# Closed-form entmax in a router, and the expert weights' sums moved from VectorE to GpSimd

### What is the reference?

```python
def entmax_bisect(X, alpha=1.5, n_iter=25):
    Xs = X * (alpha - 1.0)
    tau_lo = max(Xs) - 1.0;  tau_hi = max(Xs) - (1.0 / d) ** (alpha - 1.0)
    dm = tau_hi - tau_lo
    for _ in range(n_iter):
        dm = dm * 0.5
        tau_m = tau_lo + dm
        f_m = sum(maximum(Xs - tau_m, 0.0) ** 2) - 1.0
        tau_lo = where(f_m * f_lo >= 0.0, tau_m, tau_lo)
    p = maximum(Xs - tau_m, 0.0) ** 2
    return p / sum(p)

gates = entmax_bisect(xt @ Wr + br)          # (tokens, 8)
gates = where(gates > 1e-9, gates, 0.0)
h = relu(einsum('td,edf->etf', xt, W1) + b1)  # D = 256, F = 1024
y = einsum('etf,efd->etd', h, W2) + b2
out = einsum('etd,te->td', y, gates)
x = layernorm(x + out)                        # 8 sequences of 512 tokens
```

### Which lines change?

In the router, bisection is replaced by a closed form: with z the logits less their maximum, `margin` holds all 8x8 differences, an expert is in the support when the sum of squares of the margins above it is under 4, and the threshold follows from the mean and spread of the support and one square root, a power on GpSimd. It is done in three pieces, in steps -1, 0 and 1 of the first pair and in steps 18, 21 and 25 for each later one. The first pair's gates are there earlier, so the first expert is gated like the others, and the ungated path goes. The weight sums move into GpSimd's stream, in every step ahead of the hidden low halves (behind the addition of an expert where there is one).

```diff
@@ GpSimd @@
+            def sum_weights(q):
+                s = q % RAWS
+                ...
+                pool.wait_ge(raw_loaded[s], (q // RAWS + 1) * 2 * DMA)
+                if q >= RAWS:
+                    pool.wait_ge(w_split, q - RAWS + 1)
+                nc.gpsimd.tensor_tensor(out=raw[:, s, 8 * P:10 * P]..., in0=part(0)..., in1=raw[:, s, P:3 * P]...,
+                                        op=ALU.subtract).then_inc(w_summed, 1)
+                pool.wait_ge(w_summed, 3 * q + 1)
+                nc.gpsimd.tensor_tensor(out=part(10), in0=part(9), in1=part(1), op=ALU.subtract).then_inc(w_summed, 1)
+                pool.wait_ge(w_summed, 3 * q + 2)
+                nc.gpsimd.tensor_tensor(out=part(11), in0=part(3), in1=part(10), op=ALU.add).then_inc(w_summed, 1)
-            def add_first(j):
-                ...
+            def root(p):
+                pool.wait_ge(disc_ready, p + 1)
+                nc.gpsimd.tensor_tensor(out=tau[:, 5, :], in0=tau[:, 4, :], in1=neg_half..., op=ALU.pow).then_inc(root_ready, 1)
+            for q in range(2):
+                sum_weights(q)
             for t in range(2):
                 inverse_root(t)
-            for m in range(7):
+            for m in range(4):
+                low_t(0, m)
+            sum_weights(2)
+            for m in range(4, 7):
                 low_t(0, m)
             for w in range(-1, QUADS):
                 ...
-                if FP * 2 <= w < FP * 3:
-                    add_first(w % FP)
-                if w >= FP * 2:
+                if w == 1:
+                    root(0)
+                if w >= 0 and p + 1 < PAIRS and i == 24:
+                    root(p + 1)
+                if w >= FP:
                     add_expert(w // FP - 1, w % FP)
+                if w + 4 < QPP:
+                    sum_weights(w + 4)
                 if w + 1 < QUADS:
                     for k in (C11, C22, C21):
                         low_hidden(w + 1, k)
@@ VectorE @@
-            def sum_weights(q):
-                ...
-            def open_scores(p): ...
-            def bisect(n): ...            # 5 operations, 25 times a pair
+            def compare_scores(p):        # step -1; 18 of the pair before
+                # score = logits + br; top = max; score -= top
+                # margin = score_i - score_j  (128 x 512); margin = max(margin, 0) * margin
+            def find_support(p):          # step 0; 21: 12 operations, 11 of them small
+                ...
+            def close_gates(p):           # step 1; 25
+                dve.wait_ge(root_ready, p + 1)
+                ...                       # 7 small operations, then the gates
...
-                elif more:
-                    bisect(steps + 1)
-                if w + 4 < QPP:
-                    sum_weights(w + 4)
...
@@ gate_out @@
-                if n:
-                    if n > 1:
-                        dve.wait_ge(acc_added, added(n - 1, j))
-                    ...
-                else:
-                    nc.vector.tensor_scalar(t_sum[:, j, :], out_bank(j), b2_col(e, j % 2), None, ALU.add).then_inc(out_gated, 1)
+                if n:
+                    dve.wait_ge(acc_added, added(n - 1, j))
+                dve.wait_ge(gate_loaded[n % 2], (n // 2 + 1) * DMA)
+                ...
@@ TensorE, SyncE, ScalarE @@
-                    if w == CLOSED:       # 6
+                    if w == 1:
                         transpose_gates(0)
-                    if p and i == 0:
-                        transpose_gates(p)
+                    if p + 1 < PAIRS and i == 26:
+                        transpose_gates(p + 1)
```

More of the change, by code:

```diff
@@ L27 @@
 EPS = 1e-5
-NITER = 25
 THRESH = 1e-9
@@ L1114, in expert_mixture @@
         gate_bc = [sb(f"gate_bc{s}", [P, 2 * S]) for s in range(2)]
-        gate_first = sb("gate_first", [P, 2 * S])
         hid_hi, hid_lo = (sb(f"hid_{n}", [P, 4, S], F32R) for n in ("hi", "lo"))
@@ L1125, in expert_mixture @@
         work = sb("work", [P, NB, E])
-        tau = sb("tau", [P, 4, NB])
+        tau = sb("tau", [P, 6, NB])
+        margin = sb("margin", [P, NB, E, E])
         gates = sb("gates", [P, E, NB])
@@ L1148, in expert_mixture @@
         var_ready, rstd_ready, z_ready = sem("m_var"), sem("m_rstd_s"), sem("m_z_ready")
-        gates_ready, first_loaded, first_added = (sem(n) for n in ("gates_ready", "first_loaded", "first_added"))
+        gates_ready, disc_ready, root_ready = (sem(n) for n in ("gates_ready", "disc_ready", "root_ready"))
         dve_done = sem("m_dve_done")
@@ L1158, in added @@
         def added(n, j):
-            return 4 * (n - 1) + j + 1
+            return 4 * n + j + 1
         def x_moments(p, t):
@@ L1188, in summed, with gate_step @@
             return 6 * q - 1 + place if q else place - (place > 2)
[L1190 to L1193, removed]
+        def gate_step(w):
+            if w < FP:
+                return 0, {-1: "compare", 0: "support", 1: "close"}.get(w)
+            p, i = w // QPP + 1, w % QPP
+            return (p, {18: "compare", 21: "support", 25: "close"}.get(i)) if p < PAIRS else (p, None)
         block = ctx.enter_context(nc.Block())
@@ L1224, in load_gate @@
                 sp.wait_ge(gates_stored, (p + 1) * DMA)
-                if n >= 3:
+                if n >= 2:
                     sp.wait_ge(out_gated, 4 * (n - 1))
-                dst, done = (gate_bc[n % 2], gate_loaded[n % 2]) if n else (gate_first, first_loaded)
-                sp.dma_start(dst[:, :], gate_rows[p:p + 1, e * 2 * S:(e + 1) * 2 * S].to_broadcast([P, 2 * S])).then_inc(done, DMA)
+                sp.dma_start(gate_bc[n % 2][:, :], gate_rows[p:p + 1, e * 2 * S:(e + 1) * 2 * S].to_broadcast([P, 2 * S])
+                             ).then_inc(gate_loaded[n % 2], DMA)
             def store_gates(p):
@@ L1274, in _ @@
                         load_x(p + 1)
-                    if w == CLOSED + 1:
+                    if w == 2:
                         store_gates(0)
-                        load_gate(0, 1)
                         load_gate(0, 0)
-                    if p and i == 1:
-                        store_gates(p)
-                    if i % FP == 1 and (p or i > CLOSED + 1):
+                    if i == 27 and p + 1 < PAIRS:
+                        store_gates(p + 1)
+                    if i % FP == 1 and w > 2:
                         load_gate(p, i // FP)
@@ L1301, in _, with part @@
                                     base=0, pattern=[[-1, P]], channel_multiplier=1).then_inc(ident_ready, 1)
+            def sum_weights(q):
+                s = q % RAWS
+                def part(n):
+                    return raw[:, s, n * P:(n + 1) * P]
+                pool.wait_ge(raw_loaded[s], (q // RAWS + 1) * 2 * DMA)
+                if q >= RAWS:
+                    pool.wait_ge(w_split, q - RAWS + 1)
+                nc.gpsimd.tensor_tensor(out=raw[:, s, 8 * P:10 * P].rearrange("p (n c) -> p n c", n=2),
+                                        in0=part(0).unsqueeze(1).to_broadcast([P, 2, P]),
+                                        in1=raw[:, s, P:3 * P].rearrange("p (n c) -> p n c", n=2),
+                                        op=ALU.subtract).then_inc(w_summed, 1)
[3 more added lines that the diff above has]
+                nc.gpsimd.tensor_tensor(out=part(11), in0=part(3), in1=part(10), op=ALU.add).then_inc(w_summed, 1)
             def inverse_root(n):
@@ L1315, in low_hidden @@
                                         op=ALU.subtract).then_inc(hid_ready, 1)
-            def add_first(j):
[L1318 to L1324, removed]
+            def root(p):
+                pool.wait_ge(disc_ready, p + 1)
+                nc.gpsimd.tensor_tensor(out=tau[:, 5, :], in0=tau[:, 4, :], in1=neg_half[:, 0:1].to_broadcast([P, NB]),
+                                        op=ALU.pow).then_inc(root_ready, 1)
             def add_expert(n, j):
                 at = acc[n // E % 2][:, j % 2, (j // 2) * S:(j // 2 + 1) * S]
-                if n == 1:
-                    pool.wait_ge(first_added, 2 * j + 2)
-                else:
+                if n:
                     pool.wait_ge(acc_added, added(n - 1, j))
@@ L1363, in high_weights @@
             def high_weights(q):
-                act.wait_ge(w_summed, q + 1)
+                act.wait_ge(w_summed, 3 * q + 3)
                 if q >= RING:
@@ L1445, in _ @@
                     relu(w, C12)
-                    if w == CLOSED + 1:
+                    if w == 2:
                         keep_gates(0)
-                    if p and i == 1:
-                        keep_gates(p)
+                    if p + 1 < PAIRS and i == 27:
+                        keep_gates(p + 1)
                     if p and 3 <= i < 7:
@@ L1528, in sum_tokens @@
                     dve.wait_ge(spare_free, spare_fill(p, "x", 3) + 1)
-                    dve.wait_ge(first_added, 8)
                 one = chained(nc.vector.tensor_tensor(out=t_sum[:, 2, :], in0=b12, in1=b22, op=ALU.add))
```

(57 more changed lines are left out.)

### Where does the old version spend its time?

The page is one execution under the profiler, slowest core; times in us unless marked ns, Lnnn a source line. Parts: engine busy times, 40 slices in busy tenths (PEclk is TensorE's granted clock), DMA queues, the critical chain, the costliest instruction groups (busy, mean ns, idle before and its releaser), DMA issues. The chain is left out here.

```text
span 2733.6 us, 35592 instructions
## 1 busy us (share of the span) xinstructions
PE 2524.4 (92%) x11574; PEld 2061.5 (75%) x11574; DVE 1916.4 (70%) x3422; ACT 1332.4 (49%) x2288; POOL 1284.5 (47%) x1162
## 2 busy tenths in 40 slices
PE   7999999999999999936889889999999999999997
PEld 5788778887888788825667667878778787788886
DVE  2677777778777777748878887565875658755445
ACT  3455555565555555523345444444444444444443
POOL 2244554445444544423254445444655546555454
PEclk8999999999999999978999999999999999999998
DMA  4110020001100010024445444443344434344441
GB/s 154 59 31 31 31 70 31 31 31 33 64 27 29 10 37 31 23 78 160 145 162 173 160 152 155 167 166 135 144 158 163 160 145 152 143 160 154 164 163 67
DMA packets 99965, 283.56 MB, mean 104 GB/s; under 512 B 6384, under 2 KB 76416, under 8 KB 83456
## 3 DMA queue, kind: packets, MB, share of 16 engines
q1 hardware_dynamic: 99712, 282.01, 30.0%
q10 hardware_dynamic: 128, 0.03, 0.0%
HBM read 212.42 MB, written 69.60 MB: 103 GB/s over the span
## 5 line engine op out<-in xcount | busy, mean ns | idle before, releaser
L1314 POOL TENSOR_TENSOR hid_lo<-full,hid_hi 128x512 fp32r<-128x512 f32 x384 | 497.3, 1307 | 749.0 <-ACT full L1414 507.7
L1711 PE MATMUL m_ps<-m_t_hi,m_w 128*128 128x512 f32 x896 | 365.1, 407 | 84.1 <-DVE full L1589 59.3
L1711 PE MATMUL m_ps<-hid_hi,m_w 128*128 128x512 f32 x1024 | 407.2, 398 | 7.0 <-DVE gated L1607 6.7
L1713 PE MATMUL m_ps<-hid_hi,m_w 128*128 128x512 f32 x1024 | 404.0, 395 | 0.0
L1712 PE MATMUL m_ps<-hid_lo,m_w 128*128 128x512 f32 x1024 | 403.7, 394 | 0.0
L1589 DVE SCALAR_TENSOR_TENSOR full<-m_ps,bias_cols,sum 128x512 f32<-128x512 f32 x384 | 287.9, 750 | 155.2 <-PE m_ps L1713 136.6
L1712 PE MATMUL m_ps<-m_t_lo,m_w 128*128 128x512 f32 x896 | 355.9, 397 | 0.0
L1713 PE MATMUL m_ps<-m_t_hi,m_w 128*128 128x512 f32 x896 | 355.8, 397 | 0.0
L1411 ACT ACTIVATE hid_hi<-m_ps,bias_cols 128x512 fp32r<-128x512 f32 x128 | 88.3, 690 | 474.1 <-PE m_ps L1713 474.1
L1418 ACT ACTIVATE hid_hi<-full 128x512 fp32r<-128x512 f32 x256 | 161.9, 632 | 290.9 <-DVE full L1589 290.8
L1711 PEld LDWEIGHTS m_ps<-m_t_hi,m_w 128*128 128x128 f32 x896 | 172.2, 192 | 151.2 <-DVE full L1589 75.4
(11 more groups left out here) (184 smaller groups left out, 5689.0 us busy)
## 6 DMA issues: line engine op xcount, KB each, us to landing
m_w<-prepared SPq DMA_DIRECT2D x96, 1408.0 KB, 6.0
prepared<-m_w SPq DMA_DIRECT2D x32, 1408.0 KB, 5.8
h_store<-h_out SPq DMA_DIRECT2D x32, 512.0 KB, 3.2
m_raw<-in_L_ffn_W SPq DMA_DIRECT2D x64, 256.0 KB, 6.4
gate_bc<-gate_rows SPq DMA_DIRECT2D x31, 512.0 KB, 6.9
h_in<-h_store SPq DMA_DIRECT2D x24, 512.0 KB, 4.4
h_in<-in_L_attn_x SPq DMA_DIRECT2D x8, 512.0 KB, 5.1
raw<-in_L_attn_Wf SPq DMA_DIRECT2D x8, 512.0 KB, 7.9
```

What stands on the lines that cost most here:

```text
L1314: nc.gpsimd.tensor_tensor(out=hid_lo[:, k, :], in0=full[:, k, :], in1=f32(hid_hi[:, k, :]), op=ALU.subtract).then_inc(hid_ready, 1)
L1711: nc.tensor.matmul(out, w[0], x[0], start=first, stop=False, skip_group_check=True)
L1713: return nc.tensor.matmul(out, w[1], x[0], start=False, stop=last, skip_group_check=True)
```

### How long did it take before?

| | |
|---|---|
| median of three executions | 2732.36 us (2730.82 to 2738.14) |
| profiled execution, its own time | 2735.29 us |
| span of the trace | 2733.6 us |
| TensorE busy | 2524.4 us, 92% |
| VectorE busy | 1916.4 us, 70% |
| ScalarE busy | 1332.4 us, 49% |
| GpSimd busy | 1284.5 us, 47% |

### Did it help?

New time over old: 0.9662, so faster.

| | before | after |
|---|---|---|
| median of four executions each | 2731.89 us | 2641.36 us (2635.34 to 2644.70) |
| ratio | | 0.9662 (95% interval 0.9637 to 0.9686) |
| span of the trace | 2733.6 us | 2642.9 us |
| VectorE busy | 1916.4 us | 1739.8 us |
| GpSimd busy | 1284.5 us | 1362.8 us |

What follows compares the result with a forecast made beforehand. VectorE's order was taken to bound the first pair, TensorE the other three. Gains of 54, 8 and 6 us less 3 us for later weights made 65 us: 2667 us, range 2640 to 2702.

Steps and rivals of the forecast that it cites:

- VectorE bounds the first pair and TensorE the others: Expert part: VectorE's order sets the first pair's step, about 12.3 us; TensorE's pace sets the other three pairs.
- eight bisections ahead of and in the opening step: Start of the first pair: removing these bisections from VectorE was to give about 8 us.
- the other steps of the first pair, 1.7 us times 32: First pair of the expert part: steps at about 10.6 us were to give back 1.7 us each, 54 us.
- later weights at the start: Start of the expert part: weights arriving later were to cost 3 us.
- later pairs: Stretches with bisections, 412 and 429 matmuls per 100 us instead of 447, were to give about 6 us.
- In the first pair the pace is 356 to 370 per 100 us, about 12.3 us a step: First pair before the change: TensorE's matmuls per 100 us, against 447 at full pace, 10.1 us a step.
- the one after (10.6 us): First pair after the change: steps forecast at about 10.6 us, with VectorE's own step at 7 or 8 us.
- 54 us beside 56 us: First pair: the 54 us given back, checked against TensorE's 56 us of waits for VectorE, gating and gates included.
- The share of the sums: VectorE's step: moving the weight sums removes 784 + 889 + 553 ns, 2.2 us; GpSimd gains about 1.6 us.
- GpSimd's sums would stretch the weight split: VectorE in the first pair: a partial loss, called nearer than the slower case, keeping half of the 54 us.
- The way it could have gone wrong: GpSimd waits for raw weights, hidden low halves come late, first-pair steps grow 1 us: 2760 us; chance of slower 0.03.

### Why was the prediction right in direction and too small?

**The cause.** The kernel gained 90.5 us mostly because VectorE no longer makes the bisections in the first pair of the expert part. By the traces that pair went from 439.5 to 359.2 us, 80.3 us less. With the closed form alone and the weight sums left on VectorE it took 381.2 us, 58.3 us less (the kernel 2664.01 us, 70.5 us less); with the sums moved alone it took 417.5 us, 22.1 us less (the kernel 2710.31 us, 24.2 us less). With early gates and moved sums kept, but the bisections' instructions put back on tiles that nothing reads, it took 418.2 us: 59.0 us of the gain were gone. (That kernel took 2730.41 us in all, level with before, because its second and third pairs, with both kinds of gate work, also ran 19 us longer than before.) So it is VectorE's own work that held TensorE. Whether the bisections' number, their length or their place in the step counts most was not tried. TensorE's waits for VectorE in the pair fell from 76.7 to 23.7 us, and its busy time for the same matmuls from 363.6 to 337.8 us.

The forecast said that VectorE bounds the first pair and TensorE the others, and that holds: before, TensorE was busy 83% of the first pair and 98% of the second. Its terms, against the traces:

| term | forecast | measured |
|---|---|---|
| eight bisections ahead of and in the opening step | 8 us | 8.9 us |
| the other steps of the first pair, 1.7 us times 32 | 54 us | 71.4 us |
| later weights at the start | -3 us | -1.4 us |
| later pairs | 6 us | 11.8 us |
| in all | 65 us | 90.7 us |

**The step that failed: "In the first pair the pace is 356 to 370 per 100 us, about 12.3 us a step".** That pace was read between 1500 and 1700 us, in the second half of the pair, and taken for all 32 steps. Earlier it is lower: TensorE issued 309 matmuls between 1300 and 1400 us. (VectorE stood at 82% in both of the rows read, not at 82 to 86%, which changes nothing in the sum.) The opening step went from 21.3 to 12.5 us, which is the row of the eight bisections. The 16 steps behind it took 14.0 us each before and 11.4 us after, 2.5 us less where 1.7 were forecast. The last 15 took 13.0 us before and 10.9 us after, 2.1 us less; these are the steps that the pace was read from, and they are longer than 12.3 us because TensorE also makes transposes there, 698 instructions in 15 steps, 46.5 a step and not 45. So the pace before was put too low by 0.7 to 1.7 us a step, the one after (10.6 us) by 0.3 to 0.8 us, and the first error outweighed the second.

The sum was held against TensorE's waits, 54 us beside 56 us, and that agreement was luck. The waits had been counted from 1300 us on, and 20 us of them lie before; and the 25.8 us by which TensorE's own busy time fell are no waits.

**The share of the sums.** The forecast took 2.2 us a step off VectorE for the sums. Moved alone they gave 22.1 us in the first pair, 0.7 us a step, and moved on top of the closed form 22.0 us. In the trace before they take 62 us of VectorE, but when they leave, VectorE's busy time falls by 30 us only, because the operations that stay take longer: the bisection's 128x64 operation went from 422 to 547 ns, its 128x8 operation from 217 to 382 ns, the weight split from 1980 to 2204 ns. Undisturbed the three sums take 0.42 + 0.29 + 0.29 us, about 1.0 us; so, as an estimate, 29 of the 62 us were work and 33 us were time in which GpSimd held them up. By that reading the work left VectorE, and the holding up went over to its neighbours. That GpSimd's sums would stretch the weight split was named in the forecast as a danger.

**The start.** In the changed kernel ScalarE's first copy for the second sum comes 38.9 us behind the retention layers' last addition on VectorE (`h_out`), and 38.7 us with the sums moved alone. It was 37.3 us before, and 37.2 us with the closed form alone, where VectorE makes the sums. So some 1.5 us are lost. The copy stands behind the rounding of the third quad's weights, which now waits for GpSimd, in whose stream these sums come behind four low halves of the tokens. VectorE, then ScalarE, in the changed kernel; then both with the closed form alone:

```profile
1209.21 1.23 DVE L215 TENSOR_TENSOR h_out<-z,lnv 128x1024 f32<-128x1024 f32 x1
1246.81 1.38 ACT L1390 ACTIVATE m_w<-m_raw 128x1408 fp32r<-128x1408 f32 x1 [3.67 <-POOL m_raw L1320]
```
```profile
1202.96 1.23 DVE L215 TENSOR_TENSOR h_out<-z,lnv 128x1024 f32<-128x1024 f32 x1
1238.88 1.38 ACT L1365 ACTIVATE m_w<-m_raw 128x1408 fp32r<-128x1408 f32 x1 [2.29 <-DVE m_raw L1486]
```
The first copies of these two kernels, at 1248.09 and 1240.17 us, are 7.9 us apart; 6.2 us of that lie in the retention layers, which are the same in both, and tell nothing of the change. Another placing at the start was not tried.

**The later pairs.** Forecast 6 us, measured 7.4 + 4.1 + 0.3 = 11.8 us. TensorE already ran near its pace there, so 105 fewer instructions of VectorE in each of the second and third pairs bring little. The excess over the forecast is not safe: three kernels with the same work there (the changed one, the one with the sums left on VectorE, the one with the sums behind the hidden halves) took between 341.1 and 345.1 us for such a pair.

**The way it could have gone wrong** was that GpSimd waits in its stream and the hidden halves come late. GpSimd did wait for raw weights, 8.7 us in all, but it had idle time ahead of the hidden halves. The danger was real on the other side: with the sums behind the hidden halves instead of ahead of them the kernel took 2708.29 us, because the sums then came too late for ScalarE (79.6 us of waits), which passes the delay on to TensorE (60.9 us). The place is worth 67 us, the move some 22 us on top of the closed form: so placed, the move is a loss of 44 us against the closed form alone.

### What carries over to other kernels?

Cut a pipelined stretch at an event that occurs once in a step and take the length of every step from it before summing; a rate from one window hides steps that are longer elsewhere. When work moves between two engines that hold each other up, price what leaves by its undisturbed length and not by the length seen in the crowded trace; here VectorE's busy time fell by about that length (29 us as an estimate, 30 us measured), and not by the 62 us that the moved operations had taken. When a producer moves to another in-order engine, look for the first consumer in the next step: its place in the new stream can be worth more than the move.

### What did the runs show of the hardware?

VectorE and GpSimd can shut each other out for a whole operation. VectorE's three sums in the kernel before, the first two of them at the start, when GpSimd was idle, then all three beside two hidden halves of GpSimd, whose rows follow:

```profile
1219.34 0.42 DVE L1485 TENSOR_TENSOR m_raw<-m_raw 128x256 f32<-128x256 f32 x1 [8.77 <-DMA m_raw<-in_L_ffn_W]
1219.80 0.29 DVE L1488 TENSOR_TENSOR m_raw<-m_raw 128x128 f32<-128x128 f32 x1
...
1507.71 1.48 DVE L1485 TENSOR_TENSOR m_raw<-m_raw 128x256 f32<-128x256 f32 x1
1509.22 1.25 DVE L1488 TENSOR_TENSOR m_raw<-m_raw 128x128 f32<-128x128 f32 x1
1510.51 0.29 DVE L1489 TENSOR_TENSOR m_raw<-m_raw 128x128 f32<-128x128 f32 x1
```
```profile
1507.64 1.27 POOL L1314 TENSOR_TENSOR hid_lo<-full,hid_hi 128x512 fp32r<-128x512 f32 x1 [3.72 <-ACT full L1414]
1509.06 1.27 POOL L1314 TENSOR_TENSOR hid_lo<-full,hid_hi 128x512 fp32r<-128x512 f32 x1
```
The same 128x128 operation takes 1.25 us beside GpSimd and 0.29 us when GpSimd is idle; beside GpSimd the first two end about 0.28 and 0.14 us behind GpSimd's. The Trainium skill says this on the page "SBUF — State Buffer", section "Who interferes with whom": a VectorE instruction with two SBUF inputs contends with a GpSimd instruction that reads SBUF, and the loser is blocked, not slowed. These rows agree. It holds in the other direction too: GpSimd's 128x128 sum took 0.46 us undisturbed and 1.72 us beside a weight split. Not every operation of VectorE is held up: with three more operations of GpSimd in each step, the means of the block sums, which read PSUM (750 ns), and of the bisection's reduction (220 ns) stayed as they were, while its 128x8 operation, which has one tile as input, went from 217 to 382 ns.

Undisturbed, GpSimd needed 0.72 and 0.45 us for the 128x256 and 128x128 sums, VectorE 0.42 and 0.29 us. The Trainium skill, page "Perfetto Trace Analysis", section "Optimizing Scalar/DVE Operations", warns that moving work between these two might not help because they share a read port. Here it helped by 22 to 24 us, and VectorE's busy time fell by half of what the sums had taken there, 30 of 62 us.
